# Graph attention with its node pass on one core: output rows made one turn later, both chunks' short steps joined, exponentials ahead of the projected rows

### What does this kernel compute?

```python
xl = (x @ Wl + bl).reshape(n, H, C)
xr = (x @ Wr + br).reshape(n, H, C)
e_feat = (edge_attr @ We).reshape(-1, H, C)
e = leaky_relu(xl[src] + xr[dst] + e_feat, negative_slope=0.2)
logits = einsum('ehc,hc->eh', e, att)
m = segment_max(logits, dst, num_segments=n)
ex = exp(logits - m[dst])
denom = segment_sum(ex, dst, num_segments=n)
alpha = ex / (denom[dst] + 1e-16)
out = segment_sum(alpha[..., None] * xl[src], dst, num_segments=n)
out = gelu(out.reshape(n, H * C) + bias) + x
out = (out - mean(out)) / sqrt(var(out) + LN_EPS) * gamma + beta      # first norm
...
x = layernorm(x + out)                                                # second norm, the output
```

### What does the change do?

Of the layer norms, `ln1` and `ln2` become one object each with 16 slots for both chunks, where there were two of 8 slots each; statistics, root, reciprocal and shift are made for both chunks in one instruction each. The second norm of both chunks of a turn is applied and stored in the next turn (the first turn works on zeros and stores nothing). In the edge unit, ScalarE's exponentials and start rows of a later half stand ahead of the projected rows of an earlier one, and TensorE's last turn back stands ahead of its last projection.

```diff
     def scalar(self, act, m, scattered):
         self.gelu(act, m)
-        self.ln2[1].take_root(act, m, self.k["ln_eps"])
-        self.norm2(act, m, 1, self.sh.rows((m - 1) * 2 + 1))
-        self.ln1[0].take_root(act, m, self.k["ln_eps"])
-        self.norm1(act, m, 0, self.ln1[1])
+        self.ln2.take_root(act, m, self.k["ln_eps"])
+        self.norm2(act, m)
+        self.ln1.take_root(act, m, self.k["ln_eps"])
+        self.norm1(act, m, 0)
         self.store_before(act, m)
         self.norm1(act, m, 1)
-        self.ln2[0].take_root(act, m, self.k["ln_eps"])
-        self.norm2(act, m, 0, self.sh.rows(m * 2))
-        act.wait_ge(self.out_ready[0], m + 1)
-        self.store(act, m, 0)
...
+    def norm2(self, act, m):
+        act.wait_ge(self.ln2.ready, m + 1)
+        for b in range(2):
+            n = self.sh.rows((m - 1) * 2 + b)
+            act.wait_ge(self.stored[b], 16 * m + 16)
+            self.ln2.apply(act, self.o[b], self.z2[b], n, b * T).then_inc(self.out_ready[b], 1)
...
     def vector(self, dve, m, scattered):
         n0, n1 = self.sh.rows(m * 2), self.sh.rows(m * 2 + 1)
-        one, two = self.ln1
+        ln = self.ln1
         self.last_norm(dve, m, self.sh.rows((m - 1) * 2 + 1))
         self.add_x(dve, m, 0)
-        self.ln2[1].invert(dve, m)
+        self.ln2.invert(dve, m)
+        self.ln2.offset(dve, m)
         self.add_x(dve, m, 1)
-        self.ln2[1].offset(dve, m)
         dve.wait_ge(self.z1_done[0], m + 2)
-        one.take(dve, self.z1[0], n0, 0, 8)
-        one.part(dve, m)
+        ln.take(dve, self.z1[0], n0, 0)
         dve.wait_ge(self.z1_done[1], m + 2)
-        two.take(dve, self.z1[1], n1, 0, 2)
-        one.square(dve, m)
-        two.take(dve, self.z1[1], n1, 2, 4)
-        one.variance(dve, m)
-        two.take(dve, self.z1[1], n1, 4, 8)
-        one.invert(dve, m)
-        two.part(dve, m)
-        one.offset(dve, m)
+        ln.take(dve, self.z1[1], n1, T)
+        ln.part(dve, m)
+        ln.square(dve, m)
+        ln.variance(dve, m)
         self.add_beta(dve, m, 0)
-        two.square(dve, m)
-        two.variance(dve, m)
         self.add_beta(dve, m, 1)
-        two.invert(dve, m)
-        two.offset(dve, m)
-
-        one = self.ln2[0]
+        ln.invert(dve, m)
+        ln.offset(dve, m)
         self.mult_gamma(dve, m, 0)
         self.add_xb(dve, m, 0)
         dve.wait_ge(self.z2_done[0], m + 2)
-        one.take(dve, self.z2[0], n0, 0, 8)
-        one.part(dve, m)
+        self.ln2.take(dve, self.z2[0], n0, 0)
         self.mult_gamma(dve, m, 1)
-        one.square(dve, m)
-        one.variance(dve, m)
         self.add_xb(dve, m, 1)
-        one.invert(dve, m)
-        one.offset(dve, m)
...
@@ GatConv.tensor
         turn(3)
         value(3)
         turn_back(2)
+        turn_back(3)
         project(3)
-        turn_back(3)
...
@@ GatConv.scalar
         begin(2)
         weights(1)
         copy(1)
-        projected(1)
         begin(3)
         weights(2)
+        projected(1)
         copy(2)
+        weights(3)
         projected(2)
-        weights(3)
         copy(3)
         projected(3)
```

More of the change, by code:

```diff
@@ L444, with __init__ @@
 class RowNorm:
[L447 to L452, removed]
+    def __init__(self, ph, name, slots):
+        self.slots = slots
+        self.stats = ph.sb(f"{name}_stats", [P, slots, 6])
+        self.tmp = ph.sb(f"{name}_tmp", [P, 3, slots])
+        self.rooted_var = ph.sb(f"{name}_root", [P, slots])
+        self.scale = ph.sb(f"{name}_scale", [P, slots])
+        self.shift = ph.sb(f"{name}_shift", [P, slots])
         self.taken = ph.sem(f"{name}_taken")
@@ L459, in __init__, with take @@
         self.ready = ph.sem(f"{name}_ready")
[L461 to L464, removed]
+    def take(self, dve, z, n, slot):
+        for j in range(T):
+            ins = dve.bn_stats(self.stats[0:n, slot + j, :], z[0:n, j, :])
+        if slot + T == self.slots:
             ins.then_inc(self.taken, 1)
@@ L498, in offset, with apply @@
                                  op0=ALU.mult, op1=ALU.mult).then_inc(self.ready, 1)
[L500 to L503, removed]
+    def apply(self, act, out, z, n, slot):
+        for j in range(T):
+            at = slot + j
+            ins = act.activation(out[0:n, j, :], z[0:n, j, :], ACT.Identity, bias=self.shift[0:n, at:at + 1],
+                                 scale=self.scale[0:n, at:at + 1])
         return ins
@@ L514, in __init__ @@
             [ph.sb(f"{n}{b}", [P, T, D]) for b in range(2)] for n in ("sums", "x", "z1", "z2", "o"))
-        self.ln1 = [RowNorm(ph, f"ln1{b}") for b in range(2)]
-        self.ln2 = [RowNorm(ph, f"ln2{b}") for b in range(2)]
+        self.ln1, self.ln2 = RowNorm(ph, "ln1", 2 * T), RowNorm(ph, "ln2", 2 * T)
         self.sums_in, self.x_in, self.stored = ph.pair("sums_in"), ph.pair("x_in"), ph.pair("stored")
@@ L522, in grant @@
     def grant(self, pool):
-        pool.sem_inc(self.z2_done[0], 1)
         for b in range(2):
@@ L550, in gelu, with norm1 @@
             act.activation(self.sums[b][0:n, :, :], self.sums[b][0:n, :, :], ACT.Gelu).then_inc(self.gelu_done[b], 1)
-    def norm1(self, act, m, b, between=None):
+    def norm1(self, act, m, b):
         n = self.sh.rows(m * 2 + b)
[L554 to L567, removed]
+        act.wait_ge(self.ln1.ready, m + 1)
+        self.ln1.apply(act, self.z2[b], self.z1[b], n, b * T).then_inc(self.normed[b], 1)
@@ new lines, in norm2, with store @@
+    def norm2(self, act, m):
[4 more added lines that the diff above has]
+            self.ln2.apply(act, self.o[b], self.z2[b], n, b * T).then_inc(self.out_ready[b], 1)
+    def store(self, act, m):
+        for b in range(2):
+            c = m * 2 + b
+            act.dma_start(node_rows(self.out, c, self.sh), self.o[b][0:self.sh.rows(c), :, :]).then_inc(self.stored[b], 16)
@@ L569, in store_before @@
     def store_before(self, act, m):
-        act.wait_ge(self.out_ready[1], m + 1)
-        act.sem_inc(self.ph.gate, 1)
+        for b in range(2):
+            act.wait_ge(self.out_ready[b], m + 1)
+            act.sem_inc(self.ph.gate, 1)
         if isinstance(m, int):
-            self.store(act, m - 1, 1)
+            self.store(act, m - 1)
         else:
             with act.If(0 < m):
-                self.store(act, (m - 1).with_bounds(min_val=0), 1)
+                self.store(act, (m - 1).with_bounds(min_val=0))
@@ L577, in store_before @@
             with act.Else():
-                act.sem_inc(self.stored[1], 16)
+                for b in range(2):
+                    act.sem_inc(self.stored[b], 16)
     def scalar(self, act, m, scattered):
         self.gelu(act, m)
-        self.ln2[1].take_root(act, m, self.k["ln_eps"])
-        self.norm2(act, m, 1, self.sh.rows((m - 1) * 2 + 1))
-        self.ln1[0].take_root(act, m, self.k["ln_eps"])
-        self.norm1(act, m, 0, self.ln1[1])
+        self.ln2.take_root(act, m, self.k["ln_eps"])
@@ L586, in scalar @@
+        self.norm2(act, m)
+        self.ln1.take_root(act, m, self.k["ln_eps"])
+        self.norm1(act, m, 0)
         self.store_before(act, m)
         self.norm1(act, m, 1)
-        self.ln2[0].take_root(act, m, self.k["ln_eps"])
-        self.norm2(act, m, 0, self.sh.rows(m * 2))
-        act.wait_ge(self.out_ready[0], m + 1)
-        self.store(act, m, 0)
     def scalar_end(self, act):
         pairs = self.sh.node_pairs
-        self.ln2[1].take_root(act, pairs, self.k["ln_eps"])
-        self.norm2(act, pairs, 1, self.sh.rows(2 * pairs - 1))
+        self.ln2.take_root(act, pairs, self.k["ln_eps"])
@@ L597, in scalar_end @@
+        self.norm2(act, pairs)
         self.store_before(act, pairs)
         for b in range(2):
-            act.wait_ge(self.stored[b], 16 * pairs + 16 + 16 * b)
+            act.wait_ge(self.stored[b], 16 * pairs + 32)
     def vector_start(self, dve):
-        dve.memset(self.z2[1][:, :, :], 0.0).then_inc(self.z2_done[1], 1)
+        for b in range(2):
+            dve.memset(self.z2[b][:, :, :], 0.0).then_inc(self.z2_done[b], 1)
+        dve.wait_ge(self.z2_done[0], 1)
+        self.ln2.take(dve, self.z2[0], P, 0)
@@ L604, in last_norm @@
     def last_norm(self, dve, m, n):
-        two = self.ln2[1]
         dve.wait_ge(self.z2_done[1], m + 1)
-        two.take(dve, self.z2[1], n, 0, T)
-        two.part(dve, m)
-        two.square(dve, m)
-        two.variance(dve, m)
+        self.ln2.take(dve, self.z2[1], n, T)
+        self.ln2.part(dve, m)
+        self.ln2.square(dve, m)
+        self.ln2.variance(dve, m)
     def vector_end(self, dve):
@@ L616, in vector_end @@
         self.last_norm(dve, pairs, self.sh.rows(2 * pairs - 1))
-        self.ln2[1].invert(dve, pairs)
-        self.ln2[1].offset(dve, pairs)
+        self.ln2.invert(dve, pairs)
+        self.ln2.offset(dve, pairs)
     def add_x(self, dve, m, b):
```

### Where does the old version spend its time?

One profiled execution on the slowest core, in us unless ns is written; L12 is line 12 of the kernel. 1 busy time (PEld: TensorE's weight loads), 2 busy tenths in 40 slices (PEclk: granted clock), 3 DMA queues, 4 the chain that ended last, 5 costly groups with the idle time before them and its releaser, 6 DMA issues. The chain is left out here.

```text
span 11184.0 us, 167613 instructions
## 1 busy us (share of the span) xinstructions
PE 6640.9 (59%) x37142; PEld 5031.2 (45%) x37143; DVE 6252.3 (56%) x16776; ACT 4592.8 (41%) x8654; POOL 7206.7 (64%) x7581
## 2 busy tenths in 40 slices
PE   1004776677567679877768885544577554444443
PEld 1004665566566653355545554544455432222221
DVE  3335665566566656444445554333465467777776
ACT  1111221233233335444445553333455546666665
POOL 3657776777677720377766665777677675666562
PEclk9999888888799989899989997777788776667766
DMA  5997887899799978677767776777798733333332
GB/s 138 225 200 228 282 272 240 291 340 321 239 337 331 326 256 283 208 260 264 246 223 266 266 260 200 267 253 248 246 316 301 254 94 106 110 115 102 100 107 73
DMA packets 1864868, 2570.07 MB, mean 230 GB/s; under 512 B 255773, under 2 KB 1369141, under 8 KB 1864662
## 3 DMA queue, kind: packets, MB, share of 16 engines
q1 hardware_dynamic: 1134168, 1627.27, 44.1%
q10 hardware_dynamic: 504726, 564.87, 15.4%
q0 software_dynamic: 225792, 375.94, 10.8%
HBM read 1499.62 MB, written 1129.98 MB: 235 GB/s over the span
## 5 line engine op out<-in xcount | busy, mean ns | idle before, releaser
L1027 POOL DMA_INDIRECT sums_gcn<-m_result,m_idx x1176 | 1163.5, 989 | 432.3 <-issue 350.6
L1136 PE MATMUL m_n_bank<-k_ident,m_in_y 128*128 128x128 f32 x5488 | 851.9, 313 | 914.2 <-DMA m_in_y<-node_rows_c 383.3
L1019 POOL DMA_INDIRECT m_rows<-node_rows_a,m_idx x1176 | 1130.0, 961 | 339.3 <-issue 331.5
L1721 DVE TENSOR_TENSOR m_z<-m_n_bank,m_in_sums 128x512 f32<-128x512 f32 (+1 forms) x784 | 506.1, 686 | 1320.5 <-ACT m_o L1757 372.7
L1169 ACT ACTIVATE m_nodeT<-m_n_bank 128x512 f32<-128x512 f32 x980 | 534.3, 597 | 1724.5 <-PE m_n_bank L1136 1720.4
L1136 PEld LDWEIGHTS m_n_bank<-k_ident,m_in_y 128*128 128x128 f32 x5488 | 721.7, 162 | 1006.2 <-issue 816.9
L1027 POOL DMA_INDIRECT sums_eve<-m_result,m_idx x784 | 762.6, 973 | 415.5 <-issue 230.0
L1027 POOL DMA_INDIRECT sums_sage<-m_result,m_idx x784 | 762.7, 973 | 266.3 <-issue 230.2
L1632 DVE SCALAR_TENSOR_TENSOR m_acc<-m_n_bank,m_scales,m_res_b 128x128 f32<-128x128 f32 (+1 forms) x2352 | 634.3, 343 | 496.4 <-PE m_n_bank L1154 430.2
L1019 POOL DMA_INDIRECT m_rows<-node_rows_b,m_idx x784 | 755.5, 964 | 226.1 <-issue 223.4
L1575 PE MATMUL m_gram<-m_y 128*128 128x129 f32 (+1 forms) x4800 | 681.9, 306 | 315.9 <-ACT m_y L1601 314.3
(11 more groups left out here) (296 smaller groups left out, 17441.6 us busy)
## 6 DMA issues: line engine op xcount, KB each, us to landing
m_in_sums<-sums_gcn SPq DMA_DIRECT2D x291, 512.0 KB
m_in_y<-node_rows_a SPq DMA_DIRECT2D x291, 512.0 KB
sums_gcn<-k_gcn_b SPq DMA_DIRECT2D x194, 512.0 KB
node_rows_a<-m_y ACTq DMA_DIRECT2D x194, 512.0 KB
m_in_x<-in_x_dram SPq DMA_DIRECT2D x194, 512.0 KB
m_in_y<-node_rows_b SPq DMA_DIRECT2D x194, 512.0 KB
sums_eve<-k_eve_b SPq DMA_DIRECT2D x194, 512.0 KB
m_in_sums<-sums_eve SPq DMA_DIRECT2D x194, 512.0 KB
```

What stands on the lines that cost most here:

```text
L1019: pool.indirect_dma_start(self.rows[b][:, t, :], None, self.table[:, :], bass.IndirectOffsetOnAxis(self.idx[s][:, t:t + 1], 0)).then_inc(s ...
L1027: pool.indirect_dma_start(self.node_sums[:, :], bass.IndirectOffsetOnAxis(self.idx[s][:, T + t:T + t + 1], 0), self.result[b][:, t, :], No ...
L1136: mm = pe.transpose(self.n_bank[i][:, t * P:t * P + n], self.buf["y"][i // 2][0:n, H * (i % 2) + t, :], self.k["ident"][0:n, 0:n])
L1721: dve.tensor_tensor(self.z[b][0:n, half, :], ph.node_out(i, n), ph.buf["sums"][b][0:n, half, :], ALU.add).then_inc(ph.n_out_read, 1)
```

### What were the times without the change?

| what | value |
|---|---|
| time, median of 3 runs | 11201.85 us (11162.76 to 11206.03) |
| the profiled execution's own time | 11186.57 us |
| its span | 11184.0 us |
| PE busy | 6640.9 us (59%) |
| DVE busy | 6252.3 us (56%) |
| ACT busy | 4592.8 us (41%) |
| POOL busy | 7206.7 us (64%) |
| granted TensorE clock, mean | 0.835 |

### What did the forecast say?

The prediction took the last stage to be bound by the chain between VectorE and ScalarE; 5 to 6 us less per edge pair, times 24, gave about 130 us off, so 11,070 us, between 10,990 and 11,170.

### What happened to the run time?

New time over old: 0.9969, so close to no change.

The changed kernel takes 11146.06 us (median of 11 runs, 11122.72 to 11174.46) against 11183.34 us before (median of 11 runs taken beside them): a ratio of 0.9969, 95% interval 0.9961 to 0.9977, so about 35 us less (the medians are 37 us apart). Forecast were 11,070 us and a range from 10,990 to 11,170 us; the time lies in the range, but the gain is little more than a quarter of the 132 us that were forecast against the earlier median of 11201.85 us. The profiled execution took 11174.46 us, the longest of the eleven; its span is 11172.1 us against 11184.0 before.

A forecast was written before the change was run, and what follows sets the result against it.

The forecast's parts named there:

- The chain that bounds the stage: Last stage, some 2,250 us: bound by the chain between VectorE and ScalarE, with VectorE busy 232 of 300 us.
- The node turns: Node turns: output rows made beside VectorE's next-turn work, 25.55 to about 22 us; 5.85 us scan wait behind turns nearly goes.
- The late start row: Edge part: 60 us of the scans' 201.8 us waiting is a late start row, now ahead of the projected rows.
- The last divide: Edge part: the divide waited 47.1 us for TensorE; turning back before projecting takes most of it away.
- The late Gelu: First turn behind an edge pair: Gelu waits for the last projection, norm starts 4 to 5 us later; 4 us in the sum.
- The edge part: Edge part, about 36.7 us: about 4 us less per pair, from the earlier start row and the divide's shorter wait.
- The exponentials first: ScalarE's edge-unit order: the prediction names only the start row going ahead of projected rows, with no separate size for exponentials.
- The late load of x: Chunk 1's x, asked for only 4 us before use: with the late Gelu it might outweigh the turns' gain, giving 11,270 us.
- The case for a slower kernel: Last stage: late Gelu and late load of x cost more than the turns give; 11,270 us, chance of slower 0.08.
- The sum per unit: Edge pair with two turns: 3.5 turn, 2 handover, about 4 edge part, less 4 Gelu; 5 to 6 us, times 24.

### Why was the prediction wrong?

The main cause first: the new node turns save about 140 us (alone they took the kernel to 11045.02 us, ratio 0.9873), and one swap in the edge unit, TensorE's last projection put behind its last turn back, takes about 117 us back (with that swap alone undone the kernel took 11029.11 us, 152 us less than the kernel before, against 11146.06 with it). What is left is the measured 0.3%. The prediction had seen the swap's harm, but set against it a gain in the edge part that did not come; that term, 4 us less for each edge unit, is the step that failed. In the middle of the stage the edge part became 4.5 us longer.

Step by step:

- **The chain that bounds the stage.** The prediction held that the last stage goes by the chain between VectorE and ScalarE. That held for the node turns. In the edge part TensorE belongs to the chain as well: the order of two pieces of its work alone moved the time by 117 us. GpSimd and the DMA engines did have room: of VectorE's waits on this stage's tiles in the changed kernel, those that a transfer ended come to 17.4 us, 16.9 of them one wait at the stage's end.
- **The node turns.** The prediction had a turn fall from 25.55 us to about 22 us, with the output rows made beside VectorE's work, and the 5.85 us wait behind the last turn nearly go. The mechanism held: 21.75 us in the changed kernel, and the first scan follows without a wait. Its size was put too low: two turns with the handover went from 53.0 to 44.3 us where the node part stands without the swap, a gain of 8.7 us where the sum had 5.5. The joined steps have a price too: VectorE now stands 3.3 us in each turn until ScalarE has the first norm's rows (159.4 us over the stage, 27.8 before).
- **The late start row (in the step that failed).** The prediction took some 60 us of the scans' waiting for start rows that come late inside the edge units, 2.5 us a unit. They were one wait of 58.7 us ahead of the first scan of the stage; inside the units 5.4 us in all were to be had, 0.2 us a unit. The changed kernel has that one wait still, 54.9 us long.
- **The last divide (in the step that failed).** The prediction said that turning back before projecting takes most of the divide's 47.1 us of waiting away. It rose to 72.6 us. The projection had stood where TensorE had to wait anyway: the last turn back needs the divide of the half ahead of it to be done. Without the projection to fill it, TensorE stood idle 1.9 us there, 25 times (45.9 us in all, against 2.7 before), and the turn back then began no earlier than the divide ahead of it allowed. Behind that pause the turn back itself ran slower, 2.47 us at a granted clock of 0.53 where it had taken 1.42 us at 1.00; these 1.05 us are nearly all of what the divide's wait grew by, from 1.70 to 2.86 us. The swap won nothing and moved the projection, 2.75 us long in its old place and 4.89 us in the new one, to where others wait for it.
- **The late Gelu.** The prediction saw that the last projection would now hold up ScalarE's Gelu and put 4 us on each unit. The mechanism is right and the size a little small: in the unit read row by row, 4.07 us of wait for Gelu and 1.24 us for the root, 5.3 us a unit. Over the stage the changed kernel waits 85.0 and 27.6 us for the two; with the swap undone these waits are gone. The error was to weigh it as the price of a gain that did not exist.
- **The edge part.** The prediction gave it 4 us a unit less, from an earlier start row and the divide. It grew by 4.5 us, from 34.3 to 38.8. In a unit of the changed kernel the fourth scan waits 2.27 us where it waited 0.79 us, and a product waits 2.87 us for TensorE's values where it waited for nothing. With the last projection back in its place it was 36.7 us; with the node part alone 37.0 us. So about 2 us are the swap's, and some 2.5 us come with the new node turns. They go with TensorE's clock: with the node part alone, the same instructions took 33.67 us in one unit, at a mean granted clock of 0.95, and 38.66 us in another, at 0.81. The clock has two levels, 1.2 and 2.4 GHz, and such a mean is a mixture of both; a pair of a projection's 512-column matmuls took 2.05 us at the lower and 1.04 us at the upper one. Why the clock was low for longer in more of the units once the turns were shorter is open. What the traces show is that TensorE now starts its first projection 0.2 us behind VectorE's first scan and not 1.8 us, and then stands for VectorE's product before it makes the next values. But that alone does not tell the units apart: the slow one stood 1.13 us there and the fast one 1.65 us, both with the early start.
- **The exponentials first.** They were to be part of the edge part's gain. Alone they are worth nothing that the runs can tell (ratio 0.9867 with them, 0.9873 without, the swap undone in both); with the swap in place 0.24% (0.9969 with, 0.9993 without). The wait of the sums for the exponentials did go (42.4 us before, 5.0 us after), but the time moved to waits for TensorE: with the new node turns and the swap undone, the new order took the sums' wait from 59.9 to 3.4 us and raised the product's wait for TensorE's values from 23.8 to 59.7 us and the divide's from 47.1 to 59.1 us.
- **The late load of x.** The case for a slower kernel joined the late Gelu with the load of the second chunk's x, asked for shortly before its use. The load cost nothing: one wait of 16.9 us at the stage's end, where the kernel before has one of 16.6 us, and 0.5 us in the rest.

The sum per unit was 5.5 us less; the traces of the middle of the stage show 1.2 us more (87.3 to 88.5: 3.3 us less for the node turns with the late Gelu in them, 4.5 us more for the edge part), and what the changed kernel gains lies towards the ends of the stage: in the two units of three turns (78.05 to 70.53 us and 78.41 to 70.91 us for the turns), in the three units behind them (264.1 to 254.6 us together) and in the last one with turns (87.60 to 79.16 us).

The Trainium skill bears on the failed step: PSUM — Partial Sum Buffer, section "Engine vs sequencer instructions", says that the queues of ScalarE and VectorE are strictly first in, first out, and that matmuls start and complete in program order. The trace agrees: the projection, whose inputs were ready, did not pass the turn back that waited 1.86 us ahead of it, nor did Gelu pass the projected rows behind which ScalarE stood for 9.65 us. On the clock, the Trainium skill, TensorE: Matmul & The Clock Gate, section "What's actually happening", has it set by how busy TensorE has recently been. The traces agree so far as its bursts behind a node turn begin at the lower level (2.05 us for a pair of projection matmuls) and reach the upper one later (1.02 to 1.04 us).

### What carries over to other kernels?

Before an instruction is moved ahead of another in an in-order queue, ask what the one moved up waits for: if its own wait ends no earlier, the other was free where it stood, as filler, and is now in someone's way. The filler can matter twice: here, behind 1.9 us of idling, TensorE's next work ran at about half the granted clock. The place to look is who waits for the result of the one moved back, on every engine, and what stands behind that wait in its queue. A total of waits in the profile is what an engine stood, not what a swap can win; walk one instance by its times of start, and look at the count and the longest wait beside the total: here some 60 us that looked like 2.5 us in each of 24 units were one single wait. And when a change has several parts, time each alone: here one part earned about 140 us and another gave 117 us back, and together they looked like a small win.

### What did the runs show that was not expected?

- An edge part with the same instructions took from 33.67 to 38.67 us in one run of one kernel, in step with TensorE's mean granted clock (0.95 and 0.81), though VectorE's work in it was 29.87 us each time. That kernel had the new node turns and the old edge unit. In the kernel with the old node turns and the new edge orders, all of them lay between 34.20 and 34.39 us in the same stretch.
- Shorter node turns lengthened the edge part behind them by 2.7 us on average, without any edit to it, and so cost about a third of their own 8.7 us a unit.
